# Summing a chunk's items on TensorE in a rolled loop, with all tiles scaled by VectorE

**Trace summary.** One profiled execution on the slowest core, in us unless ns is written; L12 is line 12 of the kernel. 1 busy time (PEld: TensorE's weight loads), 2 busy tenths in 40 slices (PEclk: granted clock), 3 DMA queues, 4 the chain that ended last, 5 costly groups with the idle time before them and its releaser, 6 DMA issues.

```text
span 3516.7 us, 44384 instructions
## 1 busy us (share of the span) xinstructions
PE 2318.1 (66%) x8627; PEld 1632.5 (46%) x8627; DVE 1848.6 (53%) x4669; ACT 1241.2 (35%) x3921; POOL 2231.4 (63%) x2297
## 2 busy tenths in 40 slices
PE   4554027777777777767777776677743555259998
PEld 3443014555555555545555554455531111158887
DVE  7695016555655565565545544554444888641111
ACT  2322023333332333324434433444322888302221
POOL 4787665666666666667777777777773666053433
PEclk7877558888888888878888888888876566579999
DMA  5653153444444444345555555555542676201111
GB/s 180 195 152 111 29 114 91 109 109 106 114 111 115 107 113 112 104 124 142 148 168 149 149 154 164 150 149 150 155 123 78 207 211 207 73 19 51 57 54 45
DMA packets 258615, 430.84 MB, mean 123 GB/s; under 512 B 76880, under 2 KB 156402, under 8 KB 258354
## 3 DMA queue, kind: packets, MB, share of 16 engines
q0 software_dynamic: 99872, 263.78, 29.0%
q1 hardware_dynamic: 158610, 165.81, 14.9%
HBM read 340.79 MB, written 88.61 MB: 122 GB/s over the span
## 4 chain that ended last, share of the span: by engine, by line
PE 38%; DVE 22%; POOL 18%; issue 13%; DMA 4%; DVEq 3%; ACT 1%; ACTq 1%; POOLq 0%; SPq 0%
PE bank L1985 14%; POOL G L1190 11%; PE bank L1960 6%; PE bank L882 5%; PE bank L891 5%; POOL rows_d L1174 3%; POOL G L1160 2%; DVE G L1599 2%; PE bank L1968 2%; DMA shared<-xnT_d 2%; DVE bank L1522 2%; DVE acc L1615 2%; DVE G L525 2%; PE bank L1972 1%; DVEq L970 1%
## 5 line engine op out<-in xcount | busy, mean ns | idle before, releaser
L1190 POOL DMA_INDIRECT G<-tab_d,sidx x1632 | 1545.6, 947 | 659.6 <-issue 463.9
L1985 PE MATMUL bank<-G,ident 128*128 128x264 f32 x3264 | 914.5, 438 | 505.0 <-DVE G L1599 413.7
L1985 PEld LDWEIGHTS bank<-G,ident 128*128 128x128 f32 x3264 | 654.2, 213 | 774.2 <-issue 419.7
L1615 DVE TENSOR_TENSOR acc<-acc,bank 128x264 f32 x816 | 348.4, 427 | 263.8 <-PE bank L1985 242.2
L1852 ACT ACTIVATE G<-G,work 128x64 f32<-128x64 f32 x1632 | 394.8, 333 | 0.9
L1960 PE MATMUL bank<-kvw,shared 128*128 128x512 f32 x392 | 240.5, 770 | 199.9 <-DMA shared<-xnT_d 199.9
L1599 DVE TENSOR_TENSOR G<-G,bank 128x1024 f32<-128x1024 f32 x306 | 367.4, 1214 | 1.8
L1844 ACT ACTIVATE bank<-work 128x196 f32<-128x196 f32 x51 | 17.2, 338 | 663.2 <-DVE work L1586 663.2
L1960 PEld LDWEIGHTS bank<-kvw,shared 128*128 128x128 f32 x392 | 94.4, 253 | 325.3 <-issue 196.8
L1516 DVE TENSOR_TENSOR shared<-bank,bkv 128x512 f32<-128x512 f32 x98 | 67.4, 691 | 314.0 <-PE bank L1960 314.0
L1786 ACT ACTIVATE bank<-shared 128x512 f32<-128x512 f32 x98 | 58.7, 601 | 459.9 <-DVE shared L1516 354.1
(11 more groups left out here) (398 smaller groups left out, 3725.2 us busy)
## 6 DMA issues: line engine op xcount, KB each, us to landing
G<-tab_d,sidx POOLq DMA_INDIRECT x1632
acc<-x_in SPq DMA_DIRECT2D x98, 256.0 KB, 4.1
shared<-xnT_d SPq DMA_DIRECT2D x98, 256.0 KB, 3.8
accP_d<-acc SPq DMA_DIRECT2D x100, 132.0 KB
tab_d<-acc SPq DMA_DIRECT2D x49, 260.0 KB, 3.6
xnT_d<-acc SPq DMA_DIRECT2D x49, 256.0 KB, 2.5
mix_d<-acc SPq DMA_DIRECT2D x49, 256.0 KB, 3.1
G<-mix_d SPq DMA_DIRECT2D x49, 256.0 KB, 4.0
```

The costliest lines, as they stand in the source:

```text
L1190: g.indirect_dma_start(out=G[:, s, t, 0:TR], out_offset=None, in_=tab_d, in_offset=bass.IndirectOffsetOnAxis(ap=sidx[:, s, t:t + 1], axis= ...
L1615: v.tensor_tensor(a, a, bank[1 + i % NSB][:, 0:ROW], ALU.add).then_inc(sum_added, 1)
L1985: last = te.matmul(bank[1 + i % NSB][:, 0:ROW], ident[:, :], G[:, s, i * IT + k, :], start=(k == 0), stop=(k == IT - 1))
```

**Starting point.**

| | before |
|---|---|
| median of three executions | 3512.77 us (3511.07 to 3520.04) |
| the profiled execution | 3518.52 us |
| its span in the profile | 3516.7 us |
| TensorE busy, matmuls | 2318.1 us (66%) |
| VectorE busy | 1848.6 us (53%) |
| ScalarE busy | 1241.2 us (35%) |
| GpSimd busy | 2231.4 us (63%) |
| mean granted TensorE clock | 0.805 |
| row gathers, L1190 | 1632, 947 ns each, 1545.6 us |
| item sums on TensorE, L1985 | 3264 matmuls, 438 ns each, 914.5 us |
| scaling of a group on VectorE, L1599 | 306, 1214 ns each, 367.4 us |
| scaling on ScalarE, L1852 | 1632, 333 ns each, 394.8 us |
| additions to the accumulator, L1615 | 816, 427 ns each, 348.4 us |

**Task.**

```python
src = jnp.concatenate([edge_index[0], loops]); dst = jnp.concatenate([edge_index[1], loops])
xp = (x @ W).reshape(n, H, C)                       # H = 4, C = 64
alpha = leaky_relu(a_src[src] + a_dst[dst], 0.2)
amax = segment_max(alpha, dst)
ex = jnp.exp(alpha - amax[dst])
denom = segment_sum(ex, dst)
msg = xp[src] * (ex / denom[dst])[..., None]
agg = segment_sum(msg, dst)
...
k, v = _ln(k), _ln(v)                               # attention layer, per head
kv = jnp.einsum('bhnd,bhne->bhde', k, v) / HW
```

**Change tried.** TensorE's sixteen unrolled items of a chunk become a loop of eight rounds of two items, with the tile's address computed from the loop's register. VectorE scales all eight groups of tiles, and ScalarE none. In the kv chunks the second reduction of squares moves from after item 7 to after item 11, and the two normalisations from after items 10 and 12 to after items 13 and 14. The loading of block numbers into registers no longer checks their range.

```diff
@@ def load_blocks(eng, kind, first, n):
-            _, regs = nc.values_load_multi_w_load_instructions(itab[0:1, ds(first, n)], engines=[kind], min_val=0, max_val=NB)
+            _, regs = nc.values_load_multi_w_load_instructions(itab[0:1, ds(first, n)], engines=[kind], min_val=0, max_val=NB,
+                                                                skip_runtime_bounds_check_because="block tables hold no other values")
@@ VectorE, def edge_step(c, s, u, mode):
                 for i in range(IC):
-                    if i % 2 == 0 and i // 2 + 2 < CT // 4 - ACT_G:
+                    if i % 2 == 0 and i // 2 + 2 < CT // 4:
                         scale_group(gm, i // 2 + 2)
                     add_sum(c, i, at[i])
-                    if with_kv and i == 7:
+                    if with_kv and i == 11:
                         reduce_squares(q + 1, 1, q, kk)
-                    if with_kv and i == 10:
+                    if with_kv and i == 13:
                         norm_kv(q, 0, c + NK0 + 1, kk)
-                    if with_kv and i == 12:
+                    if with_kv and i == 14:
                         norm_kv(q + 1, 1, c + NK0 + 1, kk)
@@ ScalarE, def edge_act(c, s, u, mode):
                 a.activation(We, U[:, 0:U1 + U2 + U4], ACT.Exp).then_inc(w_ready, 1)
-                a.activation(Wa, U[:, own_u], ACT.Exp).then_inc(wa_ready, 1)
                 if mode == "kv":
                     square(q + 1, 1)
-                act.wait_ge(wa_ready, c + 1)
-                for t in range(CT - 4 * ACT_G, CT):
-                    for h in range(HG):
-                        g = G[:, s, t, h * CG:(h + 1) * CG]
-                        last = a.activation(g, g, ACT.Copy, scale=Wa3[:, t - (CT - 4 * ACT_G), h:h + 1])
-                last.then_inc(a_scaled, 1)
@@ TensorE
-            def sum_item(c, s, i):
-                ng = CT // 4 - ACT_G
-                if i % 2 == 0:
-                    if i // 2 < ng:
-                        pe.wait_ge(g_ready, ng * c + i // 2 + 1)
-                    else:
-                        pe.wait_ge(a_scaled, c + 1)
-                pe.wait_ge(sum_added, IC * c + i + 1)
-                for k in range(IT):
-                    last = te.matmul(bank[1 + i % NSB][:, 0:ROW], ident[:, :], G[:, s, i * IT + k, :], start=(k == 0), stop=(k == IT - 1))
-                last.then_inc(oe_used, 1)
+            def sum_items(c, s):
+
+                with pe.Fori(0, IC // 2) as j:
+                    pe.wait_ge(g_ready, CT // 4 * c + j + 1)
+                    for i in (0, 1):
+                        pe.wait_ge(sum_added, IC * c + 2 * j + (i + 1))
+                        for k in range(IT):
+                            last = te.matmul(bank[1 + i][:, 0:ROW], ident[:, :], G[:, s, ds(4 * j + (i * IT + k), 1), :].rearrange("p a r -> p (a r)"),
+                                             start=(k == 0), stop=(k == IT - 1))
+                        last.then_inc(oe_used, 1)
@@ def edge_pe(c, s, u, mode):
-                for i in range(IC):
-                    sum_item(c, s, i)
+                sum_items(c, s)
```

More of the change, by code:

```diff
@@ L15 @@
 IT = 2
-ACT_G = 2
 W = 40
@@ L145, in gps_kernel @@
         We = bank[6][:, 0:U1 + U2 + U4]
-        Wa = piece(4 * ACT_G * HG)
         GW = HG * (IC + 1)
@@ L196, in gps_kernel @@
         rows_in = [sem("rows_in0"), sem("rows_in1")]
-        u_ready, w_ready, wa_ready, g_ready, a_scaled = (
-            sem("u_ready"), sem("w_ready"), sem("wa_ready"), sem("g_ready"), sem("a_scaled"))
+        u_ready, w_ready, g_ready = (
+            sem("u_ready"), sem("w_ready"), sem("g_ready"))
         vfac = sem("vfac")
@@ L1808, in _ @@
                 act.sem_inc(flat_done, 1)
-            Wa3 = Wa.rearrange("p (t h) -> p t h", h=HG)
-            own_u = slice((CT - 4 * ACT_G) * HG, U1)
             def node_terms(c, s):
```

**Estimate beforehand.** It took consumers (TensorE's sums, VectorE) to bound the 22 key/value chunks and GpSimd's gathers the later ones; 3513 - 20 + 33, a little off for slow-clock waits, gave 3522 us, 8 times in 10 between 3482 and 3590.

**After the run.** The edit hardly moved the run time (+0.32%).

The changed kernel takes 3525.99 us (median of 35 executions, 3516.94 to 3534.07) against 3514.22 us before (35 executions, 3499.07 to 3529.77). The ratio is 1.0032 with a 95% interval of 1.0023 to 1.0041: slower by 12 us, against 3522 us predicted. The profiled execution of the changed kernel took 3517.1 us and is one of its fastest (its clock was 0.799 over the whole run, against 0.796 in the median of its executions), so the two spans nearly agree and the traces show less than the 12 us; what differs is read from the stages.

What follows compares the result with a forecast made beforehand.

Steps and rivals of the forecast that it cites:

- two regimes: Chunk loop: from about 1600 us GpSimd's gathers set the pace, nothing gained or lost; in 22 key/value chunks the consumers do.
- the range checks buy nothing in the 22 chunks: Key/value chunks: dropping the checks gains nothing, since VectorE then waits 9.79 us for a TensorE product.
- Net gain of 0.9 us a chunk from two more groups and later normalisations: Key/value chunks: +2.4 us of VectorE groups against about 3.3 us back from later normalisations; -0.9 us a chunk, -20 us.
- the two groups were priced at their full 2.4 us: Key/value chunks: VectorE gets two more groups of four tiles, 2 x 1.21 = +2.4 us a chunk.
- The later normalisations were priced at 3.3 us: Key/value chunks: TensorE finishes last sums under one normalisation and starts key/value sums under the other, about 3.3 us back.
- The loop at 0.4 to 0.5 us a round, +33 us: TensorE's loop: branches and register-made addresses exceed 0.2 us to spare; six rounds lose about 1.5 us a chunk, +33 us.
- The way to the other side: TensorE's sequencer prepares addresses and branches while the array works; loop costs nothing, 3493 us; chance of a faster kernel 0.36.
- the 20 us of the sum: Whole kernel: the -20 us term, from -0.9 us net a chunk in the 22 key/value chunks.
- the slow clock as a small correction: Whole kernel: only a little taken off the sum for the parts already waiting for a slow TensorE clock.

**Why the prediction was right in its time and wrong in its mechanism.**

**The main cause.** The change is slower by 12 us because TensorE ran at a lower granted clock in the chunks with key/value work, and that took back more than the edits had gained. Over 20 of these chunks the clock was 0.858 before and 0.824 after, the same 2560 matmuls were busy for 718 instead of 690 us, and the second key/value product of a chunk, which no edit touches, ran at the full clock (3.7 us) in 2 of the 22 chunks instead of 10. The stretch with this product became 1.47 us longer, the stretch that the edits act on, from VectorE's first scaled group to TensorE's first key/value sum, 1.05 us shorter.

What brought it about was the loop beside the other edits: with TensorE unrolled again and all else kept, the kernel took 3485.7 us, against 3526.0 us with the loop and 3514.2 us before. So the loop costs 40 us here and the rest of the change gives 27 us. Only about 0.3 us a chunk of that price is the loop's own delay (21.99 against 21.69 us for the edited stretch; 22 chunks, 7 us). The rest is the clock: 0.824 with the loop and 0.848 without it, or 324 - 270 = 54 us more of low clock over 20 chunks. Work at 1.2 GHz takes twice its time at 2.4 GHz, so that is worth up to 27 us; with 6 us of the loop's own it makes 33 us, and the 20 chunks differ by 32.6 us. The price isn't the loop's alone: with the last eight tiles scaled by ScalarE again and a loop of six rounds kept, the kernel took 3486.8 us, though the edited stretch was only 0.2 us shorter.

**That a small delay alone does this was shown without the loop.** 0.48 us of VectorE work put ahead of the first normalisation in the unrolled variant made it 68 us slower (3554.0 us, clock 0.789), 6 times its own length. Leaving 0.52 us out of each of the two normalisations, with the loop kept, made the changed kernel 68 us faster (3457.9 us, clock 0.875). The two of each pair were not run side by side; by their ratios to the kernel before the differences are 72 and 58 us. The delay brings 403 - 270 = 133 us more of low clock, worth up to 67 of the 68.3 us by which the 20 chunks differ; the shorter normalisations bring 324 - 215 = 109 us less, worth up to 55 of 62.1 us. That the length of a chunk decides, by how it lies against the points at which the clock changes, fits these runs but was not shown by itself.

**That two regimes exist and only the 22 chunks with key/value work matter: right.** In the later chunks, where GpSimd's gathers set the pace, the loading of block numbers shrank from 5.24 to 0.83 us, VectorE's wait for rows grew from 4.03 to 7.87 us, and from the end of the 22 chunks on the two kernels take 2020.7 and 2021.9 us. That the range checks buy nothing in the 22 chunks was argued from a wait that is still there (7.7 us for the product); the checks were not put back alone.

**Net gain of 0.9 us a chunk from two more groups and later normalisations: the sum was right, the terms were not.** The edited stretch went from 23.04 to 21.99 us, 1.05 us less. But the two groups were priced at their full 2.4 us. With ScalarE scaling again the stretch took 21.76 us, so they cost 0.2 us there (the last four items were unrolled in that run too). VectorE's waits for sums fell from 242.2 to 185.0 us in the change, which fits added groups that fill the waits of rounds without one. The later normalisations were priced at 3.3 us; with ScalarE scaling and the later places the stretch was 1.3 us shorter than before. Two errors of about 2 us cancelled.

**The loop at 0.4 to 0.5 us a round, +33 us: the step that failed.** The prediction had branches and addresses pushing TensorE past VectorE in six rounds, by a figure that no row gave and no run bears out. In the traces two rounds take 4.32 us in the loop and 4.21 us unrolled: 0.05 us a round. The total of 3522 us came out near the measured 3526 us by luck: the loop's price of 40 us arose, for the most part, through the slow clock, much of it in a stretch that the loop doesn't touch.

**The way to the other side, a loop that costs nothing and a time of 3493 us:** the loop does cost something, but the size of the rest was good: unrolled, the kernel took 3486 us, 27 us less than before against the 20 us of the sum.

**The missing term.** The prediction treated the slow clock as a small correction. The kernel before already had it: the second product of a chunk took 3.69 us in some chunks and 5.39 us in others, with the same work. Rows of one chunk could not show that; the series of chunks does. The Trainium skill, "TensorE: Matmul & The Clock Gate", section "Part 1: The HAM clock gate (the "warmup" mystery)", says that the gate looks at activity on a time base of its own, which doesn't start with the kernel. That fits these alternating chunks. The Trainium skill, in the same section, puts the penalty of the ramp, the slow first matmuls, at under 1% of a typical kernel's span, and advises against fitting to a count of them. Here the clock fell and rose in every chunk, and 0.48 us a chunk moved the kernel by about 2%.

**What stays open:** which chunk lengths are good. Unrolled and with ScalarE scaling again, two kernels of different work both have chunks of 44.4 us, which speaks for preferred lengths, but no run varied the length in small steps. With TensorE's waits filled by matmuls of zeros the change is still slower, by 15.7 us (3487.6 against 3471.9 us), and the clock is still lower (0.886 against 0.922), which is enough to account for the difference; why it is lower was not isolated.

**What to carry to other kernels.**

In a loop whose period is set by TensorE in turn with another engine, look at the granted clock and at the duration of one and the same matmul over many rounds before pricing an edit: where it takes two values, a delay of some tenths of a microsecond can cost or give several times its length, and an edit must be judged by a run beside one that differs only by a small delay. Work given to an engine costs only what exceeds the waits that it already has in those rounds. Filling TensorE's waits with harmless matmuls can pay (3513 to 3472 us here).

**What the runs showed of the hardware that was not expected.**

- The granted clock fell to 0.50 while TensorE was busy without a gap in the records: 2.00 us of each 2 us in the key/value sums, then the first product at 1.2 GHz. It fell during these sums in each of the 20 chunks. The Trainium skill, "TensorE: Matmul & The Clock Gate", section "HAM oscillation — how this bites in real kernels", ties the fall to idle gaps of TensorE. That agrees with the falls at the waits for the second product's input and for the first scaled group, and with the filling of these waits (0.824 to 0.886), not with this one.
- A loop of eight rounds on TensorE with register-made addresses costs about 0.05 us a round beside VectorE, and 16 matmuls take 4.1 us in it at the full clock.
- Leaving out the range checks of sixteen loaded numbers took the loading on VectorE from 5.24 to 0.83 us (read from the idle time ahead of the next instruction).
